# Block 2: relative bias on TensorE, and one third of the reciprocal as a power on GpSimd

### What does this kernel compute?

```python
def laplacian_attn_fn(x):
    mu = math.sqrt(0.5)
    std = math.sqrt(0.25 * math.pi)
    return (1.0 + jax.lax.erf((x - mu) / (std * math.sqrt(2.0)))) * 0.5
...
qk = silu(x @ wqk + bqk)
q = qk * gamma[0] + beta[0]
k = qk * gamma[1] + beta[1]
v = silu(x @ wv + bv)
scale = 1.0 / S
sim = jnp.einsum('bid,bjd->bij', q, k) * scale
sim = sim + rel_pos_bias(S, rel_bias, DIM_QK ** 0.5)[None, :, :]
attn = laplacian_attn_fn(sim)
causal_mask = jnp.triu(jnp.ones((S, S), dtype=bool), k=1)
attn = jnp.where(causal_mask[None, :, :], 0.0, attn)
return jnp.einsum('bij,bjd->bid', attn, v)
```

### What does the change do?

Bias, z, and the last third of the division move.

The relative bias is scaled so that it can be added to the raw scores, and TensorE adds it into PSUM as a product of the identity with the bias tile. ScalarE makes z from PSUM (Identity for the first 256 columns, Gelu for all 384). For the last 128 columns ScalarE also takes the absolute values of z and of the Gelu, and GpSimd raises |z| to the power of -1, masks it and multiplies it by |gelu|. VectorE keeps the reciprocal and the product of the first 256 columns. The constant tiles `tiny` and `minus` are new.

```diff
@@ -133,6 +133,8 @@
         bucket = sb("bucket", [NBUCKET, BIASW])
         bias_row = sb("bias_row", [P, BIASW])
         rel = sb("rel", [P, L])
+        tiny = sb("tiny", [P, 1])
+        minus = sb("minus", [P, P])
         causal = sb("causal", [P, P])
         att = sb("att", [P, 3, 2, 3 * P])
         att_z, att_g, att_r = (att[:, z] for z in range(3))
@@ -255,7 +257,7 @@
         x_flat = a["L0_attn_x"].rearrange("b l d -> (b l) d").rearrange("(i p) d -> p i d", p=P)
         out_flat = out.rearrange("b l d -> (b l) d").rearrange("(i p) d -> p i d", p=P)
 
-        CONSTS = 12
+        CONSTS = 14
 
         block = ctx.enter_context(nc.Block())
 
@@ -452,10 +454,19 @@
         def pool_block2(gp):
 
             for b in range(NB):
+                u = b % 2
                 gp.wait_ge(S("gelu2"), b + 1)
-                for lo in (0, L):
-                    part = att_g[:, b % 2, lo:lo + P]
-                    gp.tensor_tensor(part, part, causal[:], ALU.mult).then_inc(S("masked2"), 1)
+                part = att_g[:, u, 0:P]
+                gp.tensor_tensor(part, part, causal[:], ALU.mult).then_inc(S("masked2"), 1)
+                gp.wait_ge(S("abs2"), 2 * b + 2)
+                part = att_r[:, u, L:L + P]
+                gp.tensor_tensor(part, part, minus[:], ALU.pow).then_inc(S("masked2"), 1)
+                if b >= 2:
+                    gp.wait_ge(S("o_ps2"), b - 1)
+                gp.wait_ge(S("masked2"), 4 * b + 2)
+                gp.tensor_tensor(part, part, causal[:], ALU.mult).then_inc(S("masked2"), 1)
+                gp.wait_ge(S("masked2"), 4 * b + 3)
+                gp.tensor_tensor(att_z[:, u, L:L + P], att_g[:, u, L:L + P], part, ALU.mult).then_inc(S("masked2"), 1)
 
         def pool_block4(gp):
 
@@ -477,6 +488,8 @@
 
             gp.affine_select(out=before[:], in_=ones[:], compare_op=ALU.is_gt, fill=0.0, base=0,
                              pattern=[[1, P]], channel_multiplier=-1).then_inc(S("consts"), 1)
+            gp.memset(tiny[:], TINY).then_inc(S("consts"), 1)
+            gp.memset(minus[:], -1.0).then_inc(S("consts"), 1)
             gp.affine_select(out=causal[:], in_=ones[:], compare_op=ALU.is_ge, fill=0.0, base=0,
                              pattern=[[1, P]], channel_multiplier=-1).then_inc(S("consts"), 1)
             gp.iota(desc[:], [[-1, E]], base=E, channel_multiplier=0, allow_small_or_imprecise_dtypes=True)\
@@ -623,10 +636,21 @@
                     values(c - 1)
             values(NCH - 1)
             for b in range(NB):
+                u, scale = b % 2, 1.0 / L / STD
                 if b >= 2:
                     act.wait_ge(S("phi2"), b - 1)
-                act.wait_ge(S("z2"), b + 1)
-                act.activation(att_g[:, b % 2, :], att_z[:, b % 2, :], ACT.Gelu).then_inc(S("gelu2"), 1)
+                    act.wait_ge(S("o_ps2"), b - 1)
+                act.wait_ge(S("s_ps2"), b + 1)
+                act.activation(att_z[:, u, 0:L], bank(6 + u, 0, L), ACT.Identity, scale=scale, bias=tiny[:, 0:1])\
+                    .then_inc(S("z2"), 1)
+                act.activation(att_g[:, u, :], bank(6 + u, 0, L + P), ACT.Gelu, scale=scale, bias=tiny[:, 0:1])\
+                    .then_inc(S("gelu2"), 1)
+                if b >= 2:
+                    act.wait_ge(S("masked2"), 4 * (b - 1))
+                act.activation(att_r[:, u, L:L + P], bank(6 + u, L, L + P), ACT.Abs, scale=scale, bias=tiny[:, 0:1])\
+                    .then_inc(S("abs2"), 1)
+                act.wait_ge(S("gelu2"), b + 1)
+                act.activation(att_g[:, u, L:L + P], att_g[:, u, L:L + P], ACT.Abs).then_inc(S("abs2"), 1)
 
         def act_omega(act):
 
@@ -907,13 +931,17 @@
 
             def scores(b):
                 if b >= 2:
-                    pe.wait_ge(S("z2"), b - 1)
+                    pe.wait_ge(S("gelu2"), b - 1)
+                    pe.wait_ge(S("abs2"), 2 * (b - 1))
                 pe.wait_ge(S("k2"), b // 2 + 1)
                 t0 = b * L
-                pe.matmul(bank(6 + b % 2, 0, L), buf_b[:, t0:t0 + P], buf_a[:, t0:t0 + L], start=True, stop=True)
+                pe.matmul(bank(6 + b % 2, 0, L), buf_b[:, t0:t0 + P], buf_a[:, t0:t0 + L], start=True, stop=False)
+                pe.matmul(bank(6 + b % 2, 0, L), ident[:], rel[:], start=False, stop=True)
                 pe.matmul(bank(6 + b % 2, L, L + P), buf_b[:, t0 + P:t0 + L], buf_a[:, t0 + P:t0 + L],
-                          start=True, stop=True).then_inc(S("s_ps2"), 1)
-
+                          start=True, stop=False)
+                pe.matmul(bank(6 + b % 2, L, L + P), ident[:], rel[:, 0:P], start=False, stop=True).then_inc(S("s_ps2"), 1)
+
+            pe.wait_ge(S("rel_in"), 16)
             scores(0)
             for b in range(NB):
                 if b + 1 < NB:
@@ -922,6 +950,7 @@
                 if b >= 2:
                     pe.wait_ge(S("x_add2"), b - 1)
                 pe.wait_ge(S("phi2"), b + 1)
+                pe.wait_ge(S("masked2"), 4 * b + 4)
                 i = 2 * b
                 o = 2 + b % 2
                 pe.matmul(bank(o, 0, P), att_z[:, b % 2, 0:P], buf_c[:, tile_cols(i)], start=True, stop=True)
@@ -1417,7 +1446,7 @@
             v.tensor_scalar(table_all[:], ones[0:NBUCKET, :], table[:, 0:1], None, ALU.mult).then_inc(S("table"), 1)
             v.wait_ge(S("bias_ps"), 1)
 
-            v.tensor_scalar(bias_row[:], bank(7, 0, BIASW), math.sqrt(D) / STD, -MU / STD, ALU.mult, ALU.add)\
+            v.tensor_scalar(bias_row[:], bank(7, 0, BIASW), math.sqrt(D) * L, -MU * L, ALU.mult, ALU.add)\
                 .then_inc(S("bias_row"), 1)
 
         def dve_block2(v, ch):
@@ -1437,28 +1466,17 @@
                 v.tensor_scalar(buf_b[:, chunk_cols(c)], hid[:, c % 2, :], cols1[:, 2:3], cols1[:, 4:5], ALU.mult, ALU.add)\
                     .then_inc(S("k2"), 1)
 
-            v.wait_ge(S("rel_in"), 16)
-
             def zed(b):
                 u = b % 2
-                if b >= 2:
-                    v.wait_ge(S("o_ps2"), b - 1)
-                v.wait_ge(S("s_ps2"), b + 1)
-                scale = 1.0 / L / STD
-                ch(v.scalar_tensor_tensor(out=att_z[:, u, 0:L], in0=bank(6 + u, 0, L), scalar=scale, in1=rel[:],
-                                          op0=ALU.mult, op1=ALU.add))
-                ch.link(v.scalar_tensor_tensor(out=att_z[:, u, L:L + P], in0=bank(6 + u, L, L + P), scalar=scale,
-                                               in1=rel[:, 0:P], op0=ALU.mult, op1=ALU.add))
-                v.tensor_scalar(att_z[:, u, :], att_z[:, u, :], TINY, None, ALU.add).then_inc(S("z2"), 1)
                 v.wait_ge(S("z2"), b + 1)
-                ch.link(v.reciprocal(att_r[:, u, :], att_z[:, u, :]))
+                ch.link(v.reciprocal(att_r[:, u, 0:L], att_z[:, u, 0:L]))
 
             def phi(b):
                 u = b % 2
                 v.wait_ge(S("gelu2"), b + 1)
-                v.wait_ge(S("masked2"), 2 * b + 2)
-
-                v.tensor_tensor(att_z[:, u, :], att_g[:, u, :], att_r[:, u, :], ALU.mult).then_inc(S("phi2"), 1)
+                v.wait_ge(S("masked2"), 4 * b + 1)
+
+                v.tensor_tensor(att_z[:, u, 0:L], att_g[:, u, 0:L], att_r[:, u, 0:L], ALU.mult).then_inc(S("phi2"), 1)
 
             def add(b):
                 v.wait_ge(S("o_ps2"), b + 1)
```

### Where does the old version spend its time?

One profiled execution on the slowest core, in us unless ns is written; L12 is line 12 of the kernel. 1 busy time (PEld: TensorE's weight loads), 2 busy tenths in 40 slices (PEclk: granted clock), 3 DMA queues, 4 the chain that ended last, 5 costly groups with the idle time before them and its releaser, 6 DMA issues.

```text
span 982.5 us, 14215 instructions
## 1 busy us (share of the span) xinstructions
PE 744.1 (76%) x4064; PEld 488.4 (50%) x4065; DVE 586.6 (60%) x1385; ACT 346.1 (35%) x748; POOL 196.4 (20%) x213
## 2 busy tenths in 40 slices
PE   4553999825446983618999987599999999962994
PEld 2441777614444762616666654355555555552773
DVE  5855433369954436994645668766666666564342
ACT  3311333253112325302222223466655565620331
POOL 1002677601104770050000000000000000001673
PEclk9855999958557996856999998799999999985998
DMA  6930111291011111010000002712233320010124
GB/s 200 355 117 16 46 51 54 46 296 71 0 44 30 52 49 43 1 40 1 1 1 0 0 0 49 140 25 23 24 33 33 32 26 7 1 44 9 42 51 113
DMA packets 54238, 53.18 MB, mean 54 GB/s; under 512 B 7696, under 2 KB 44080, under 8 KB 53808
## 3 DMA queue, kind: packets, MB, share of 16 engines
q1 hardware_dynamic: 48528, 41.07, 17.6%
q0 software_dynamic: 5664, 11.55, 4.4%
HBM read 39.23 MB, written 13.37 MB: 54 GB/s over the span
## 4 chain that ended last, share of the span: by engine, by line
PE 52%; DVE 24%; POOL 10%; issue 8%; DMA 3%; ACT 2%; SPq 0%; POOLq 0%; DVEq 0%; ACTq 0%
PE psum L1068 13%; POOL y_rows L437 6%; PE psum L1054 6%; PE psum L961 4%; PE psum L962 4%; PE psum L1042 4%; POOL xs L428 4%; PE psum L844 3%; PE psum L978 3%; PE psum L749 3%; PE psum L808 3%; DVE stats L1139 2%; DVE att L1454 2%; PE psum L860 2%; DVE w_b L1506 2%
## 5 line engine op out<-in xcount | busy, mean ns | idle before, releaser
L428 POOL DMA_INDIRECT xs<-x_rows_dram,row_in x88 | 84.8, 964 | 610.7 <-DVE row_in L1309 578.4
L1068 PE MATMUL psum<-w 128*9 128x256 f32 x512 | 132.6, 382 | 0.7
L1656 DVE TENSOR_REDUCE low<-psum 128x2 f32<-128x512 f32 x128 | 88.1, 689 | 62.4 <-PE psum L1042 42.5
L749 PE MATMUL psum<-ident,xn 128*128 128x128 f32 x128 | 31.2, 397 | 89.1 <-DVE xn L1163 89.1
L437 POOL DMA_INDIRECT y_rows<-ys,row_out x88 | 86.0, 978 | 40.7 <-issue 21.0
L1368 DVE TENSOR_TENSOR hid<-psum,b_all 128x512 f32<-128x512 f32 x64 | 44.2, 691 | 63.7 <-PE psum L844 57.7
L569 ACT ACTIVATE xst<-psum 128x128 f32<-128x128 f32 x88 | 24.4, 277 | 152.5 <-PE psum L834 152.5
L844 PE MATMUL psum<-w_a,xst 128*128 x128 | 70.0, 633 | 4.9 <-issue 3.7
L749 PEld LDWEIGHTS psum<-ident,xn 128*128 128x128 f32 x128 | 23.0, 213 | 96.0 <-DVE xn L1163 76.0
L860 PE MATMUL psum<-w_a,hidt 128*128 x512 | 67.8, 275 | 0.0
L1554 DVE TENSOR_TENSOR hidt<-hid,psum 128x512 f32<-128x512 f32 x48 | 33.0, 687 | 54.7 <-ACT hid L679 54.7
(11 more groups left out here) (258 smaller groups left out, 1349.2 us busy)
## 6 DMA issues: line engine op xcount, KB each, us to landing
w_a<-in_L_ffn_W SPq DMA_DIRECT2D x2, 2048.0 KB, 10.2
b_all<-in_L_ffn_b SPq DMA_DIRECT2D x2, 2048.0 KB, 19.5
x_rows_dram<-xn SPq DMA_DIRECT2D x12, 256.0 KB, 2.8
buf_a<-y_rows SPq DMA_DIRECT2D x12, 256.0 KB, 4.0
w_b<-q_dram SPq DMA_DIRECT2D x48, 64.0 KB
w_b<-k_dram SPq DMA_DIRECT2D x48, 64.0 KB
w_b<-in_L_ffn_W SPq DMA_DIRECT2D x1, 2048.0 KB, 15.4
xs<-x_rows_dram,row_in POOLq DMA_INDIRECT x88, 2.5
```

The lines of the kernel that those rows point to most:

```text
L428: gp.indirect_dma_start(out=xs[:, j % 4, :], out_offset=None, in_=x_rows_dram[:, :], in_offset=bass.IndirectOffsetOnAxis(ap=row_in[:, j:j ...
L749: last = pe.transpose(bank(c % 2, j * P, (j + 1) * P), xn[:, TPC * c + j, :], ident[:])
L1068: last = pe.matmul(psum[32 * (h % 4):32 * (h % 4) + HD + 1, 4, (h // 4 % 2) * L:(h // 4 % 2 + 1) * L], v_seq[:, u, kt, h, :], probs_t[:, i ...
L1656: v.tensor_reduce(low[:, i % 4, :], bank(i % 4).rearrange("p (t k) -> p t k", t=2), AX.X, ALU.min)\
```

### How fast was the old version?

| what | value |
|---|---|
| time, median of 3 runs | 985.2 us (984.63 to 986.1) |
| span of the profiled execution | 982.5 us |
| PE (TensorE) busy | 744.1 us, 76% |
| DVE (VectorE) busy | 586.6 us, 60% |
| ACT (ScalarE) busy | 346.1 us, 35% |
| POOL (GpSimd) busy | 196.4 us, 20% |
| chain that ended last | PE 52%, DVE 24%, POOL 10%, issue 8% |

### What did the forecast say?

VectorE bounded the old loop; afterwards GpSimd or the loop over TensorE, ScalarE and GpSimd, likeliest about 4.0 us a sequence. Eight periods save 6.5 us, a longer start returns about 1.3: 5.2 off, 980.0 us, range 971.0 to 1001.0.

### Did it help?

Slower: a run takes 14.6% more time than it did.

The changed kernel takes 1128.55 us (1128.11 to 1128.68, median of 4 runs), the kernel before in the same session 985.65 us: 1.1457 times as long, 95% interval 1.1441 to 1.1473, so 142.9 us more. The span of the profiled execution is 1126.8 us.

What follows compares the result with a forecast made beforehand.

Steps and rivals of the forecast that it cites:

- the power's price: GpSimd's power in the loop over sequences, priced by no profile row: taken as about 2 us, four to five mask multiplies.
- worst case: GpSimd's power takes some 5 us, GpSimd needs 6.6 us a sequence, time about 999 us; chance of slower 0.35.
- VectorE's floor: VectorE's work per sequence without bias adds, tiny add and a third of reciprocal and product: about 2.9 us.
- GpSimd's floor: GpSimd's work per sequence: 1.4 us plus the power and some 0.2 of waits, 3.6 us in all.
- the longer way: Loop from one sequence's values to those two on, over TensorE, ScalarE, GpSimd: half clock, 7.5 us plus power per two sequences.
- TensorE's doubled work: Bias adds on TensorE cost as much again as the scores: 4.7 us a sequence at half clock, 2.3 at full.

### Why was the prediction wrong?

The main cause: one power of -1 on GpSimd, 128 partitions by 128 columns, takes 20.78 us. Eight of them follow each other on one engine, with three operations of 0.45 us around each, so the loop over sequences takes 22.27 us a sequence where it took 4.8 to 4.9. With a multiply in place of the power and nothing else changed, the kernel took 971.4 us instead of 1128.6.

- **The step that failed: the power's price.** The prediction took it as about 2 us, between four and five times the mask multiply of the same tile, and as some 5 us in its worst case. It measured 20.78 us, ten times the estimate, four times the worst case and 46 times the multiply. The profile before held no power on GpSimd, so the multiply's 0.456 us gave only a size of tile, not a price of the function. With the power taken of 64 columns instead of 128 one took 10.55 us, so the price goes by the column: about 0.16 us each and 0.33 us beside. With ones as the base in place of |z| one took the same 20.78 us. Why a column is so dear, no run shows, and no exponent other than -1 was tried. VectorE's reciprocal took 2.55 us for 384 columns, 0.0066 us a column: for the same result GpSimd's power needs some 24 times as long a column.
- **A factor for the multiply is none for the power.** The Trainium skill, page "GPSIMD Engine Reference", section 4.1 (Engine selection), sends elementwise add, multiply and maximum to VectorE and calls GpSimd about two times slower for such operations with two inputs. For the multiply the trace is near that: 0.456 us for 128 columns on GpSimd against 0.558 us for 384 on VectorE before and 0.561 us for 256 after, which is 2.5 and 1.6 times as long a column. The power's 20.78 us shows that such a factor belongs to the functions it was taken for.
- **Right: VectorE bounded the loop, and its floor.** The prediction put VectorE's floor without the bias adds and the third block at about 2.9 us a sequence. With the power replaced by a multiply a sequence took 2.99 us, VectorE busy 11.51 of 11.95 us. With the bias moved but the division left whole on VectorE it took 4.01 us and the kernel 979.5 us: moving the bias gains 5.4 us by itself.
- **Right in kind: GpSimd's floor.** The prediction wrote it as 1.4 us and some waits plus the power. With the power's measured 20.78 us the sum is 22.2 to 22.4 us; 22.27 was measured. Above a power of about 3.2 us the prediction saw the gain gone; by the measured price that is (3.2 - 0.33) / 0.16, some 18 columns instead of 128, and VectorE would keep the division of the other 110. This is an estimate; no run tried such a split.
- **Not the cause: the longer way and TensorE's doubled work.** The prediction let the way from one sequence's values to those of the second after it, over TensorE, ScalarE and GpSimd, cost up to 4.7 us a sequence at half clock. With a multiply in the power's place the granted clock stood at 1.00 (the 2.4 GHz level) with TensorE busy 8.66 of 11.95 us, and after the first two sequences that way did not bind. Two of its terms were off without weight. TensorE's work at half clock was put at 4.7 us a sequence, from a stretch that held 12 matmuls where a sequence has 10; at a granted clock of 0.50 it measured 4.18. ScalarE's two passes for the absolute values, 0.37 and 0.32 us, were not counted; GpSimd never waited for them ahead of the power. In the kernel before, TensorE was busy 16.1 of 29.65 us of the loop, at a mean granted clock of 0.62, and in the changed kernel about 4.1 of 22.27 us at 0.50 to 0.58, mostly the 1.2 GHz level.
- **ScalarE's new functions cost no table loads in the loop.** Identity, Gelu and Abs alternate there, and one load of 1.28 us stands ahead of the first Gelu, as one did before. What changed is its place: it ran beside VectorE's first z in the kernel before (from 228.22 us), and now stands on the chain between the first Identity and the first Gelu (from 229.46 us). The Trainium skill, page "ScalarE: Activation LUTs", section "Table sets: the hidden batching unit", says that cheap functions such as identity and abs lie in every set; the trace agrees, as the loop shows no load but that one.

Where the time went, in sum: the power adds 8 x (20.78 - 0.45) = 162.6 us to GpSimd's queue over a multiply, and the kernel is 157.1 us slower than with the multiply (1128.55 less 971.44). In the two traces 154.3 us of that lie in the loop: from GpSimd's first mask to the last residual add it is 180.4 us with the power and 26.1 with the multiply. So some 8 us of GpSimd's added time are hidden; with the multiply GpSimd waited 7.0 us for ScalarE between 236 and 256 us, and with the power not at all after the first mask. What the second half could have given with a power as cheap as a multiply is 8.1 us, 979.51 less 971.44: that is about all there was to win by taking a third of the division off VectorE.

### What carries over to other kernels?

Before work moves to an engine, price that very function there; the time of another function on the same tile is no guide (here 0.45 us for the multiply, 20.78 for the power), and if the trace holds none, the range has to be wide enough for tens of times, not for two. Set the price that would break even (here about 3.2 us for a power, an estimate from GpSimd's other work) beside the most there is to win (8 us of 985): when the loss has no known ceiling and the gain has one, the odds belong on the loss. And split a change in two before it is judged: here the bias on TensorE gained 5.4 us by itself and was hidden under the loss of the power.

### What did the runs show of the hardware that was not expected?

GpSimd's power to the exponent -1 in float32 takes 0.160 us a column of 128 partitions (20.776 us for 128 columns, 10.554 us for 64), the same for a base of ones as for this kernel's data, and all eight in the loop take 20.77 to 20.81 us.
